# Storing and loading h with all 128 partitions in a four-layer graph network

## What was changed

The store of hs takes partitions 0 to 127 instead of 1 to 127, and so does its load into L1, whose row 0 is no longer set to zero once ahead of the loop. The carry writes row 0 of the tile that is stored, so in `l0a` it now waits until the store of that tile has landed. To leave room for it the key load, the 0/1 matrix, the segment sums, the carries, the means and their store come two iterations later in `l0a`, which grows from 7 to 9 iterations beyond its 99 steps.

```diff
-        def carry(act, s, b, j, width, sums):
+        def carry(act, s, b, j, width, sums, kept=None):
...
             if nj == 0:
                 act.wait_ge(msg_made.sem, msg_made.at(s + 1))
+            if kept:
+                act.wait_ge(kept.sem(nb), kept.at(s + 1 if nj == 0 else s, nb))
             act.activation(M[0:1, nb, nj, 0:width], sums[0:1, j, 0:width], ACT.Copy).then_inc(carried.sem, 1)
...
         def l0a_dve(dve):
             dve.memset(M[:, :, :, F:F + 1], 1.0)
-            dve.memset(L[0:1, :, 1], 0.0)
...
-                for s, b in steps_at(k, r, 6, NS):
+                for s, b in steps_at(k, r, 8, NS):
                     sums_ready(dve, s)
...
-                for s, b in steps_at(k, r, 4, NS):
+                for s, b in steps_at(k, r, 6, NS):
                     build_same(dve, s, b)
...
-                for s, b in steps_at(k, r, 2, NS):
+                for s, b in steps_at(k, r, 4, NS):
                     load_keys(sp, s, b)
...
                 for s, b in steps_at(k, r, 4, NS):
                     sp.wait_ge(msg_made.sem, msg_made.at(s))
                     sp.sem_inc(sp_fence, 1)
-                    sp.dma_start(hs_v[s][1:128], M[1:128, b, :, 0:F]).then_inc(stored3.sem(b), 16)
-                for s, b in steps_at(k, r, 7, NS):
+                    sp.dma_start(hs_v[s], M[:, b, :, 0:F]).then_inc(stored3.sem(b), 16)
+                for s, b in steps_at(k, r, 9, NS):
                     sp.wait_ge(sum_sb.sem, sum_sb.at(s))
...
         def l0a_act(act):
             def first(k, r):
-                for s, b in steps_at(k, r, 5, NS):
-                    carry(act, s, b, 0, F + 1, halves(SS[b % 2]))
+                for s, b in steps_at(k, r, 7, NS):
+                    carry(act, s, b, 0, F + 1, halves(SS[b % 2]), stored3)
...
-                for s, b in steps_at(k, r, 5, NS):
+                for s, b in steps_at(k, r, 7, NS):
                     sum_segment(pe, s, b, 0, F + 1, halves(SS[b % 2]))
...
-        run_phase(7, {"vector": l0a_dve, "gpsimd": l0a_pool, "sync": l0a_sp, "scalar": l0a_act, "tensor": l0a_pe,
+        run_phase(9, {"vector": l0a_dve, "gpsimd": l0a_pool, "sync": l0a_sp, "scalar": l0a_act, "tensor": l0a_pe,
...
                     sp.dma_start(L0[:, b], xs_v[s]).then_inc(fetched.sem(b), 16)
-                    sp.dma_start(L1[1:128, b], hs_v[s][1:128]).then_inc(fetched.sem(b), 16)
+                    sp.dma_start(L1[:, b], hs_v[s]).then_inc(fetched.sem(b), 16)
```

More of the change, by code:

```diff
@@ L903, in second @@
             def second(k, r):
-                for s, b in steps_at(k, r, 5, NS):
-                    carry(act, s, b, 1, F + 1, halves(SS[b % 2]))
+                for s, b in steps_at(k, r, 7, NS):
+                    carry(act, s, b, 1, F + 1, halves(SS[b % 2]), stored3)
             def third(k, r):
```

## The program it belongs to

```python
h = jnp.maximum(_layernorm(x, axis=-1), 0.0)
def sage_conv(x, src, dst, W_l, b_l, W_r, num_nodes):
    msg = x[src]
    agg = jax.ops.segment_sum(msg, dst, num_segments=num_nodes)
    cnt = jax.ops.segment_sum(jnp.ones((src.shape[0],), x.dtype), dst, num_segments=num_nodes)
    agg = agg / jnp.maximum(cnt, 1.0)[:, None]
    return agg @ W_l + b_l + x @ W_r
h1 = jax.nn.relu(sage_conv(h, src, dst, W1_l, b1, W1_r, n))
x = x + sage_conv(h1, src, dst, W2_l, b2, W2_r, n)
# then: attention over the same edges (wV / (Z + 1e-6)), a GIN layer with two
# batchnorms over all nodes, and a weighted segment sum of x @ W
```

## Where the time went without the edit

| | |
|---|---|
| profiled execution, time | 6102.34 us |
| profiled execution, span | 6100.6 us |
| mean granted TensorE clock | 0.834 |
| busy PE / DVE / ACT / POOL | 69% / 47% / 50% / 50% |
| first and last store of hs (L889, x99) | issued at 40.6 and 915.9 us |
| first and last load of hs (L1035, x99) | issued at 1279.7 and 2224.6 us |

### Profiler output for the unedited kernel

The page is one execution under the profiler, slowest core; times in us unless marked ns, Lnnn a source line. Parts: engine busy times, 40 slices in busy tenths (PEclk is TensorE's granted clock), DMA queues, the critical chain, the costliest instruction groups (busy, mean ns, idle before and its releaser), DMA issues. The chain is left out here.

```text
span 6100.6 us, 108659 instructions
## 1 busy us (share of the span) xinstructions
PE 4235.4 (69%) x21192; PEld 3271.4 (54%) x21192; DVE 2876.7 (47%) x12680; ACT 3052.4 (50%) x7819; POOL 3055.5 (50%) x3081
## 2 busy tenths in 40 slices
PE   4666667878888879999887885333376785635666
PEld 3555556766676669999555553222243354423333
DVE  4445546744444447777566663111173364421222
ACT  3555558965445559999566663000002463323544
POOL 5555547743333336556577776888606415550000
PEclk7677779999999999999677766555599998768999
DMA  4444443334444445555555553333499964436887
GB/s 87 117 118 123 121 119 114 113 97 120 123 123 120 121 142 172 170 169 174 135 141 145 149 149 99 62 62 62 82 277 320 279 174 101 101 48 223 271 271 247
DMA packets 999605, 890.83 MB, mean 146 GB/s; under 512 B 99928, under 2 KB 864803, under 8 KB 999265
## 3 DMA queue, kind: packets, MB, share of 16 engines
q1 hardware_dynamic: 869377, 723.73, 39.3%
q0 software_dynamic: 129888, 163.79, 14.0%
HBM read 543.17 MB, written 349.24 MB: 146 GB/s over the span
## 5 line engine op out<-in xcount | busy, mean ns | idle before, releaser
L537 POOL TENSOR_TENSOR dO<-dX,b 128x256 f32<-128x256 f32 x391 | 285.1, 729 | 1146.8 <-DMA xy_d<-dO 1089.6
L660 PE MATMUL bank<-dT,w1r 128*128 128x256 f32 x1564 | 516.6, 461 | 254.5 <-ACT dhid L619 254.0
L807 ACT ACTIVATE M<-bank 1x129 f32<-1x129 f32 (+2 forms) x591 | 157.8, 267 | 1038.4 <-PE bank L797 978.4
L1525 POOL DMA_INDIRECT xy_d<-AG,acc_x x198 | 309.8, 1565 | 383.9 <-ACT AG L1857 167.3
L660 PEld LDWEIGHTS bank<-dT,w1r 128*128 128x128 f32 x1564 | 311.8, 222 | 351.6 <-issue 304.8
L797 PE MATMUL bank<-M,S 128*128 128x129 f32 (+2 forms) x1188 | 318.0, 358 | 257.5 <-DVE S L785 256.3
L1583 PE MATMUL bank<-YE,P 128*128 128x128 f32 x792 | 189.5, 429 | 441.2 <-DMA YE<-ye_d,rr 441.2
L674 PE MATMUL bank<-w2lr,dhid 128*128 128x128 f32 x3128 | 474.2, 302 | 3.1 <-DVE dO L556 3.1
L674 PEld LDWEIGHTS bank<-w2lr,dhid 128*128 128x128 f32 x3128 | 459.8, 219 | 15.4 <-DVE dO L556 4.6
L769 POOL DMA_INDIRECT G<-a_d,ss_i x396 | 382.0, 965 | 140.7 <-issue 93.8
L797 PEld LDWEIGHTS bank<-M,S 128*128 128x128 f32 x1188 | 259.5, 245 | 348.0 <-issue 246.3
(11 more groups left out here) (209 smaller groups left out, 12330.8 us busy)
## 6 DMA issues: line engine op xcount, KB each, us to landing
xy_d<-dO SPq DMA_DIRECT2D x390, 256.0 KB, 3.6
xyb<-xy_d SPq DMA_DIRECT2D x195, 512.0 KB, 4.2
dX<-in_x_dram SPq DMA_DIRECT2D x390, 128.0 KB
ys<-xy_d SPq DMA_DIRECT2D x195, 256.0 KB
yb<-xy_d SPq DMA_DIRECT2D x195, 256.0 KB, 4.4
out_dram<-x SPq DMA_DIRECT2D x195, 256.0 KB
KQ<-keys_d SPq DMA_DIRECT2D x297, 128.0 KB, 4.2
a_d<-OUT SPq DMA_DIRECT2D x198, 128.0 KB, 6.5
```

Source lines behind the costliest of these rows:

```text
L537: pool.tensor_tensor(dO[0:P, b, :, 0:F], dX[0:P, b, :, :], b2[0:P, :].unsqueeze(1).to_broadcast([P, J, F]), ALU.add) \
L660: last = pe.matmul(bank[1][:, m * W:m * W + J * P], w1r[:, m * 128:(m + 1) * 128], dT[:, b % 2, 0:J * P], start=True, stop=True)
L807: act.activation(M[0:1, nb, nj, 0:width], sums[0:1, j, 0:width], ACT.Copy).then_inc(carried.sem, 1)
L1525: pool.indirect_dma_start(xy_halves, bass.IndirectOffsetOnAxis(ap=index[:, t:t + 1], axis=0), AG[:, b, a, :], None, compute_op=ALU.add).th ...
```

## On the chip

Faster: a run takes 5.6% less time than it did.

The kernel after takes 5759.75 us (median of four runs, 5749.74 to 5768.93) against 6103.95 us of the kernel before beside it: a ratio of 0.9437, with a 95% interval of 0.9417 to 0.9456. The profiled execution has a span of 5752.6 us, and the mean granted clock rose from 0.834 to 0.854.

A forecast was written before the change was run, and what follows sets the result against it. It took SyncE's issuing, held about 5 us a step behind the 127-partition DMAs, to bound l0a and l0b. 6105 - 228 (l0a) - 87 (l0b) + 10 (extra iterations) = 5800, set to 5790 us for the clock; range 5690 to 5890.

The forecast's parts named there:

- The narrow DMA is the cause, since a different DMA is held behind it in each pass: In l0a and l0b, the DMA over partitions 1 to 127 holds the next for 4.96 to 5.34 and 5.29 us.
- SyncE's issuing sets the pace: In l0a and l0b, SyncE's issuing paces, not a compute engine: TensorE has 125 of 200 and 245 of 300 us.
- A step of `l0a` falls from 8.93 to 6.6 us, by GpSimd's busy share in the dense stretch: In l0a, GpSimd's 4.9 us a step at the dense stretch's 260 of 350 saves 2.3 us, about 228 us in all.
- A step of `l0b` falls from 9.64 to 8.75 us, by TensorE at 90% of its 7.9 us of work: In l0b, TensorE becomes the limit at 90% busy, which saves 0.9 us a step, 87 us over 98 steps.
- The two extra iterations cost 10 us: In l0a, the two iterations added by the later lags give back about 10 us of the gain.
- The carry's new wait costs nothing: In l0a, the carry's wait for the store is free: store issued at lag 4, carry at lag 7.
- The sum: Whole kernel: 6105 - 228 - 87 + 10 = 5800 us, then 5790 with TensorE's clock.
- another 10 for the clock: In l0a, TensorE's clock of 0.74 may rise once it idles less, taking 5800 to 5790 us.
- The strongest slower case: The hold belongs to the queued stores' volume and stays; two added iterations of 8.93 us bring 6123 us; slower 0.02.

## Review

### Why the prediction was right, and where its steps missed

The prediction gave 5790 us with 5690 to 5890, and the time is 5759.75: direction and range hold. The cause that it named holds too; the pacemaker that it named does not, and that the time came so close is in part luck, as two terms of its sum missed in opposite directions.

- **The narrow DMA is the cause, since a different DMA is held behind it in each pass.** Right, and it is the main cause of the outcome: a DMA over 127 partitions was carried by one DMA engine instead of sixteen, by the count of small packets. The profile's packets under 512 bytes grew by 2970 = 198 x 15 when 198 such DMAs were widened to 128 partitions. The kernel before with the store and the load of hs cut to 112 partitions (from partition 1 on), and no lag or wait changed, took 5747.0 us; the kernel after with only the load back at 127 partitions took 5929.6 us; the kernel after with both back at 127 took 6113.0 us.
- **SyncE's issuing sets the pace.** This step failed. In both passes, `l0a` and `l0b`, SyncE was busy or held back to back, but the hold was a symptom. With the two narrow DMAs issued by ScalarE, none of SyncE's DMAs in these passes took over 2.1 us to issue, and the kernel still took 6085.6 us, with steps of 8.97 and 9.40 us against 8.93 and 9.64. That run alone leaves open that ScalarE, held for 1.3 and 3.9 us (medians), was the pacemaker there. But with SyncE issuing as before and about 1 us more of other issuing a step in `l0b`, that step grew by only 0.14 us, and SyncE's hold shrank from 5.35 to 4.6 us. What paced the passes was most likely the one DMA engine that moved 254 rows of 512 bytes a step: an estimate from steps and bytes puts it at 20 to 21 KB/us in the five slow passes worked out, and with the load at 97 partitions, on one engine, a step of `l0b` took 8.23 us, where 8.1 had been worked out from that rate. It stays an inference, as no trace here shows a single DMA engine.
- **A step of `l0a` falls from 8.93 to 6.6 us, by GpSimd's busy share in the dense stretch.** Too much: it fell to 7.17 us, which is 98 x 1.76 = 172 us instead of 228. GpSimd was busy 134 of 200 us there, 67%, and not the 74% that was assumed. A step took the same 7.18 us in the kernel with 112 partitions, without the later lags and the new wait, so these are not what holds it. What does is open: GpSimd ran one step in 5.8 us, and TensorE's granted clock averaged 0.89 and not 1.
- **A step of `l0b` falls from 9.64 to 8.75 us, by TensorE at 90% of its 7.9 us of work.** Too little: from the first load of hs to the last it fell to 7.63 us, 98 x 2.01 = 197 us instead of 87. The share was right, but the work was mis-sized. Between 1300 and 1600 us TensorE was busy 273 of 300 us (91%) over 38 steps, 7.2 us a step, and 7.2 / 0.91 gives the 7.9 us that a step took there. A matmul record took 273.38 / 1666 = 164 ns, against 245.27 / 1364 = 180 ns before. The mean granted clock went from 0.95 to 1.00, which by estimate accounts for 5 of these 9%. The shortening was uneven (the matmuls of the line that is L959 in the kernel before fell from 424 to 379 ns, those of L1086 there took 379 ns in both), and what made the rest is open. The mean of 7.63 us lies under 7.9 because the first ten loads were issued 5.0 us apart.
- **The two extra iterations cost 10 us.** About right, as far as the noise lets one see: the kernel after takes 13 us more than the one with 112 partitions, which has the gain without them, and with both DMAs narrow the lags and the wait cost 9 us (1 to 15).
- **The carry's new wait costs nothing.** Right with 128 partitions, as the store lands in 2.3 us (median) and no carry waited for one. The distance that the prediction gave, from lag 4 to lag 7, is one iteration too long for half of the carries, which write into the next step's tile: its store is two iterations old. With 127 partitions ScalarE waited 260.6 us for the store, in 66 carries.
- **The sum.** Forecast was 228 + 87 - 10 = 305 us, and another 10 for the clock; measured are 166 us up to the end of `l0a` and 176 us through `l0b`. The second is less than the 197 us between the loads, as the end of the pass behind its last load took 60 us instead of 40. So the first term was 56 us too large and the second 90 too small, and by luck they cancelled in part. The strongest slower case, that the hold belongs to the volume of stores and stays, is refuted: the DMA behind the widened store was issued in 0.37 us.

### What to carry to other kernels

Look at how many partitions a DMA takes before looking at its bytes: a tile of 127 partitions that leaves out one row can cost more than all 128. Here the row that was left out saved 1 KB a DMA and cost 1.8 to 2.0 us a step, and the prime widths tried, 127 and 97, were the ones that cost time; a store of 124 partitions, which can be split in four, was hidden. When an issue is long, suspect the DMA ahead of it, and count the small packets to see over how many engines it was spread. And a queue that is held back to back need not be the pacemaker: giving the DMA to another issuer moved the hold and brought 19 us of 345.

### What the runs showed of the hardware that was not expected

- In these runs the divisors of the width decided, not its size or start: in small packets a DMA, 128 and 112 (from partition 1) had 16, 124 had 4, 127 and 97 had 1.
- The hold showed on the DMA issued next in the same queue. Behind the load of 127 partitions the key load took 5.3 us to issue; with one narrow DMA a step in ScalarE's queue and nothing else, it showed on the narrow DMA of the next step, 3.9 us (median), over 5 us after the issue of the last had ended.
- One engine moved 512-byte rows at an estimated 20 to 21 KB/us, stores and loads alike, while the core's mean DMA share was 0.46: a mean over 16 DMA engines can hide one that is loaded far more than the rest.
- In 200 us late in the first pass the mean granted clock was 0.74 before and 0.89 after, between the two levels of 1.2 and 2.4 GHz, with TensorE busy 125 and 116 us and more matmuls in that time (559 and 672). In the 200 us from 240 us on it was 0.70 before and 0.80 after. The matmuls got shorter with the change; how much of the gain is theirs was not tried apart.
